# A graph-aggregation loop whose quads run split, split, plain, plain in place of split, plain, split, plain

### What is the reference?

```python
def _L0_gnn_ref(H, W, bias, edge_row, edge_col, edge_val):
    HW = H @ W
    msgs = edge_val[:, None] * HW[edge_col]
    out = jax.ops.segment_sum(msgs, edge_row, num_segments=N_NODES)
    out = out + bias
    return jax.nn.relu(out)
...
x = x + _L0_gnn_ref(_layernorm(x, axis=-1), L0_gnn_W, L0_gnn_bias, src, dst, edge_weight)
x = x + _L0_ffn_ref(_layernorm(x, axis=-1)[None], ...)[0]
```

### Which lines change?

Within a quad, TensorE and VectorE do both split chunks first and then both plain ones. The counts that TensorE waits for follow the new order of VectorE. ScalarE, GpSimd and SyncE are as they were, and so is the amount of work.

```diff
                 with pe.Fori(first, last + 1) as q:
                     for s in range(2):
                         slot = bass.ds(((q + b) % 2) * 2 + s, 1)
-                        pe.wait_ge(split_ready, 4 * q + 4 * b + (2 * s + 1))
+                        pe.wait_ge(split_ready, 4 * q + 4 * b + (s + 1))
                         pe.matmul(psum[:, 0], row_oh[:, s], g_hi[:, slot, :], start=False, stop=True, skip_group_check=True)
                         pe.matmul(psum[:, 0], row_oh[:, s], g_lo[:, slot, :], start=False, stop=True, skip_group_check=True
                                   ).then_inc(split_used, 1)
-                        pe.wait_ge(split_ready, 4 * q + 4 * b + (2 * s + 2))
+                    for s in range(2):
+                        pe.wait_ge(split_ready, 4 * q + 4 * b + (s + 3))
                         pe.matmul(psum[:, 0], row_w[:, s], ring[:, bass.ds((q % QUADS_RING) * QUAD + (2 * s + 1), 1), :],
                                   start=False, stop=True, skip_group_check=True).then_inc(plain_used, 1)
...
                 with v.Fori(first, last + 1) as q:
                     for s in range(2):
-                        slot = bass.ds(((q + b) % 2) * 2 + s, 1)
-                        split, plain = bass.ds(QUAD * q + 2 * s, 1), bass.ds(QUAD * q + (2 * s + 1), 1)
+                        slot, split = bass.ds(((q + b) % 2) * 2 + s, 1), bass.ds(QUAD * q + 2 * s, 1)
                         v.wait_ge(split_used, 2 * q + 2 * b + (s + 3))
                         v.tensor_scalar(row_oh[:, s], nodes, ssrc[:, split], None, ALU.is_equal)
                         v.wait_ge(ghi_ready, 2 * q + 2 * b + (s + 1))
                         v.scalar_tensor_tensor(g_lo[:, slot, :], ring[:, bass.ds((q % QUADS_RING) * QUAD + 2 * s, 1), :],
                                                sew[:, split], g_hi[:, slot, :].bitcast(fp32),
                                                ALU.mult, ALU.subtract).then_inc(split_ready, 1)
+                    for s in range(2):
+                        plain = bass.ds(QUAD * q + (2 * s + 1), 1)
                         v.wait_ge(plain_used, 2 * q + 2 * b + (s + 1))
                         v.tensor_scalar(row_w[:, s], nodes, ssrc[:, plain], sew[:, plain],
                                         ALU.is_equal, ALU.mult).then_inc(split_ready, 1)
```

### Where does the old version spend its time?

The page is one execution under the profiler, slowest core; times in us unless marked ns, Lnnn a source line. Parts: engine busy times, 40 slices in busy tenths (PEclk is TensorE's granted clock), DMA queues, the critical chain, the costliest instruction groups (busy, mean ns, idle before and its releaser), DMA issues. The chain is left out here.

```text
span 1126.2 us, 18541 instructions
## 1 busy us (share of the span) xinstructions
PE 930.7 (83%) x3645; PEld 635.0 (56%) x3646; DVE 839.6 (75%) x1756; ACT 543.7 (48%) x953; POOL 611.1 (54%) x526
## 2 busy tenths in 40 slices
PE   2099998369899999999999964699999999999750
PEld 0066665136566566666666652477777777777640
DVE  7988889257666677767667649688888888888736
ACT  0078888123422323333333211277878888888620
POOL 1477777667656556666666100255666555555530
PEclk8599999589999999999999986599999999999985
DMA  8254100366655556555555202389899999998739
GB/s 335 76 146 138 39 29 30 102 179 186 189 153 166 173 152 174 166 172 164 167 171 168 65 10 93 134 318 327 327 332 330 340 322 337 338 335 325 267 120 379
DMA packets 83401, 224.42 MB, mean 199 GB/s; under 512 B 18127, under 2 KB 27215, under 8 KB 82866
## 3 DMA queue, kind: packets, MB, share of 16 engines
q1 hardware_dynamic: 44466, 131.61, 32.5%
q0 software_dynamic: 34304, 84.18, 25.2%
q10 hardware_dynamic: 4608, 8.39, 2.0%
HBM read 202.38 MB, written 38.50 MB: 214 GB/s over the span
## 5 line engine op out<-in xcount | busy, mean ns | idle before, releaser
L433 POOL DMA_INDIRECT raw<-hw_dram,scan x256 | 264.7, 1034 | 160.7 <-SPq L333 80.6
L760 ACT ACTIVATE gw_hi<-raw,scan x158 | 111.6, 721 | 288.3 <-PE psum L600 208.4
L269 PE MATMUL psum<-sw_hi,xt_hi 128*128 128x512 f32 x448 | 187.1, 418 | 2.1 <-DVE acc L1052 2.1
L270 PE MATMUL psum<-sw_hi,xt_lo 128*128 128x512 f32 x448 | 179.5, 401 | 0.0
L271 PE MATMUL psum<-sw_lo,xt_hi 128*128 128x512 f32 x448 | 179.4, 401 | 0.0
L439 POOL DMA_INDIRECT scratch<-xn_dram,rec x62 | 109.0, 1759 | 114.4 <-DVEq L1187 84.1
L603 PE MATMUL psum<-raw,row_w 128*128 x316 | 165.7, 607 | 0.0
L1028 DVE SCALAR_TENSOR_TENSOR gw_lo<-raw,scan,gw_hi x158 | 118.8, 752 | 61.2 <-ACT gw_hi L760 46.2
L414 POOL DMA_INDIRECT sort_dram<-rec,work x112 | 126.4, 1129 | 69.1 <-DVEq L926 35.3
L443 POOL DMA_INDIRECT ys_dram<-scratch,rec x58 | 85.7, 1478 | 118.6 <-ACT scratch L823 104.2
L599 PE MATMUL psum<-gw_hi,row_oh 128*128 x158 | 101.3, 641 | 29.9 <-DVE gw_lo L1028 29.9
(11 more groups left out here) (255 smaller groups left out, 1810.0 us busy)
## 6 DMA issues: line engine op xcount, KB each, us to landing
scan<-in_L_ffn_w_dram SPq DMA_DIRECT2D x96, 512.0 KB, 5.2
work<-in_L_ffn_w_dram SPq DMA_DIRECT2D x96, 512.0 KB, 5.1
ys_dram<-zeros SPq DMA_DIRECT2D x4, 2048.0 KB
acc<-in_x_dram SPq DMA_DIRECT2D x1, 4096.0 KB, 13.8
hw_dram<-scratch ACTq DMA_DIRECT2D x16, 256.0 KB, 3.3
raw<-hw_dram,scan POOLq DMA_INDIRECT x256, 3.7
xn_dram<-scratch ACTq DMA_DIRECT2D x16, 256.0 KB, 3.2
raw<-ys_dram SPq DMA_DIRECT2D x8, 512.0 KB, 7.3
```

What stands on the lines that cost most here:

```text
L269: pe.matmul(o, a_hi, b_hi, start=first, stop=False)
L270: pe.matmul(o, a_lo, b_hi, start=False, stop=False)
L433: pool.indirect_dma_start(ring[:, PAIR * j + r], None, hw_dram, bass.IndirectOffsetOnAxis(sdst[:, t:t + 1], 0)).then_inc(gathered[j], 16)
L760: nc.scalar.activation(g_hi[:, bass.ds(((q + b) % 2) * 2 + s, 1), :], ring[:, bass.ds((q % QUADS_RING) * QUAD + 2 * s, 1), :], ACT.Copy, s ...
```

### How long did it take before?

| | |
|---|---|
| time, median of 3 runs | 1130.07 us (1128.86 to 1130.69) |
| time of the profiled execution | 1128.09 us |
| span of the profiled execution | 1126.2 us |
| TensorE matmul busy | 930.7 us (83%) |
| VectorE busy | 839.6 us (75%) |
| ScalarE busy | 543.7 us (48%) |
| GpSimd busy | 611.1 us (54%) |
| the loop over quads and its boundaries | about 250 to 640 us after the start |

### What happened to the run time?

Change in run time: +1.5%.

The changed kernel took 1148.1 us (median of 4 runs, 1142.9 to 1152.48), the kernel before 1130.38 us in the same runs (1128.86 to 1132.15). The ratio is 1.0154, 95% interval 1.0104 to 1.0205, which is slower. Its profiled execution took 1142.9 us, with a span of 1141.1 us.

A forecast was written before the change was run, and what follows sets the result against it. TensorE was taken to bound quads after a boundary, the gather the ends of blocks. 13 x 0.87 = 11.3 us plus 1 us for VectorE on 1130 gave 1142 us; 1141.5 us was predicted, between 1132 and 1148.

The forecast's parts named there:

- the end of a block bound by the gather: At each block's end TensorE waits for the late pair; both plain matmuls then follow, so the block ends 0.87 us later.
- Nothing later was to win it back: After a block's end, neither later quads, as the boundary follows, nor GpSimd, standing at a full ring, recover the 0.87 us.
- Nearly all of the 16 blocks: Blocks whose last split chunk is waited for, each ending one plain matmul later: 13 x 0.87 = 11.3 us.
- two gw_lo in a row: On VectorE, row_oh frees up late: up to 0.3 us TensorE idling in a quad after a boundary, mostly hidden; 1 us added.
- The sum: Whole kernel: 11.3 us at block ends plus 1 us for VectorE's gw_lo, giving 1130 + 12 = 1142 us.
- The way to the other side: At some block ends the second row_oh, free 0.87 us earlier, saves some 4 us, to 1126 us; chance of faster 0.06.

### Why was the prediction right in its mechanism and short in its size?

The main cause of the slowdown is that in the last quad of each block the first plain matmul, 0.86 us of TensorE, now runs behind a second split chunk whose gather lands late, instead of during the wait for it. With the old order put back in the last quad of each block alone, all other quads in the new order, the kernel took 1126.2 us against 1130.1 before (ratio 0.9976, interval 0.9941 to 1.0012). With the new order in that quad alone it took 1156.0 us.

- The prediction had the end of a block bound by the gather, so that the block ends one plain matmul later, 0.87 us: right. The last split chunk starts as long after the block's start as before (13.88 to 14.25 us before, 13.98 to 14.17 after), and from there to the closing matmul it is 2.37 us in place of 1.52. Two kernels that both have the new order in all other quads, with the old order in the last quad and with the new one and four spare matmuls there, have block ends 0.85 us apart. With the change nine blocks of five quads took 0.92 us more each.
- Nothing later was to win it back: right. The 15 boundaries took 158.9 us in both kernels, and GpSimd stood 17.2 us longer at the full ring (97.8 against 80.6), as much as the loop over the quads grew (442.7 against 425.7 us).
- "Nearly all of the 16 blocks" were to end like this, taken as 13: right. In the kernel before TensorE waits for the last split chunk of 13 blocks. Two blocks of four quads had all their data in time, and in the sixth block the granted clock had fallen just before.
- VectorE has to make two gw_lo in a row, which was estimated at up to 0.3 us of TensorE idling in a quad and mostly hidden: right in kind. A quad with its data in time takes 2.85 us in place of 2.66. It is hidden in blocks of five quads, whose last quad starts about 11.6 us after the block's start in both kernels, and is not in the two blocks of four quads, which lost 0.55 us each: 1.1 us in all, for which the sum had 1.
- The sum was 12 us: too small. The loop grew by 17.0 us and the median by 17.7. The two terms of the sum are there in their size: 13 blocks lost 0.85 us at their ends, 11.1 us for 11.3, and the two blocks of four quads 1.1 us for 1. The sum had no term for what the longer standstill does to TensorE itself. It stands still 1.6 to 1.8 us before the last split chunk in place of 0.6 to 1.0, and in some blocks the granted clock then falls. In the profile of the change three block ends ran at a lowered clock and took 4.01, 3.79 and 2.71 us in place of 2.37, 3.4 us together. Some 1.4 us are left, 0.4 of them at the end of the sixth block.
- That the standstill brings the falls on is shown by filling it. In the kernel with the new order only in last quads one fall to 0.50 ran on into the boundary and cost 4.9 us. Four spare matmuls put into the standstill took the time of that same kernel from 1156.0 to 1142.4 us and its loop from 447.4 to 438.6 us, with no fall left from the third block on. The Trainium skill has this in "TensorE: Matmul & The Clock Gate", section "HAM oscillation — how this bites in real kernels": TensorE waits for data between groups of matmuls, is throttled, and starts the next group at the low clock. The traces here agree in the fall itself (granted clock 0.50 after 1.86 us of waiting for gw_lo), but the waits are shorter than the 3 to 5 us of the page's kernel, and the clock fell in some blocks and not in others with nearly the same wait.
- The range was 1132 to 1148 us. The median of 1148.1 lies 0.1 us above it, and the ratio times the first median (1.0154 x 1130.07) gives 1147.5 us, just inside. The likeliest value, 1141.5 us, is near what two kernels with spare matmuls took that still have the late plain matmul, 1142.4 and 1138.6 us.
- The way to the other side, an earlier free second row_oh that would let TensorE start sooner, didn't come. The landing, not the row_oh, held the second gw_lo up; ScalarE's wait for the landing ahead of it was 1.96 us in a block end with and one without the change.

What stays open: in the first three blocks and the sixth, which lost 5.2 us together, 4.7 us lie behind the last split chunk like elsewhere; the rest, and the lowered clock that parts of them have in both kernels, wasn't taken apart. The times of most kernels scatter by 4 to 17 us from run to run. The part outside the loop alone differs by 15 us between the profiled executions; why wasn't sought. How much of the change's own 17.7 us the clock falls make up is shown in two profiled executions alone, as the times with spare matmuls in it (1138.6 us) and without (1146.2 us) have ratios whose intervals overlap. The kernels with the last quad written out behind a loop in the new order had blocks about 0.3 us shorter than others of the same order; why is open too.

### What carries over to other kernels?

When work of two kinds is reordered within a group, look at the group whose data comes last: whatever doesn't depend on the late data must be placed before the wait for it, and whatever is left behind that wait is paid in full if a serial stage follows. An order that costs little in the middle of a pipelined loop can cost its whole price in the last iteration, and then only that iteration need be written out in another order: here that took the kernel from 1148.1 back to 1126.2 us. Filling a wait of TensorE with real work can be worth more than the work's own time, as it can keep the granted clock up: here even spare work did (1156.0 to 1142.4 us).

### What did the runs show of the hardware?

- TensorE's clock can halve after a standstill of under 2 us, and for much longer than the standstill. In the kernel with the new order only in last quads TensorE stood still for 1.86 us; in the last 2.5 us of the block its granted clock was 0.62 on average, and in the next 7.8 us 0.50, with the engine fully busy. The fall cost 4.9 us. Nearly the same wait in the other blocks of five quads (1.62 to 1.93 us) brought no fall.
- More work made a kernel faster: with four matmuls into an unused PSUM bank in each block the time was 13.6 us lower (1156.0 to 1142.4 us), and the loop of the profiled execution 8.8 us shorter.
